# Combine weights on one engine, a block table in four rounds, and fewer gathers before the second attention

### What is the reference?

```python
x = x + tanh(g_xattn[0]) * xattn0(layernorm(x), ctx)
# _L0_ffn_ref(layernorm(x)), T = 4096 tokens, E = 64 experts, I = 88
scores = sigmoid(x @ gate_w.T)
topk_idx = top 8 of (scores + bias), inside the 4 best of 8 groups
topk_w = take_along_axis(scores, topk_idx, axis=1)
topk_w = topk_w / (sum(topk_w, axis=-1) + 1e-20) * 2.5
out = sum over the 8 chosen of topk_w * (silu(x @ Wg.T) * (x @ Wu.T) @ Wd.T)  +  shared(x)
x = x + tanh(g_ffn[0]) * out
# then the second attention (layer 1) and its mixture of 8 experts, 2 per token
```

### What does the change do?

The subtraction on GpSimd goes; VectorE makes the picks by three operations of its own (compare, multiply, sum), behind two of every three batches of the first half. The block table's four rounds stand behind shared batches 0 to 3, and the keys' shift moves to batches 8 to 11. The first half's additions stand behind every fourth batch from the 58th on, ten of 16 tiles; the other six go into the first steps of the second attention. GpSimd gathers 112 sets of rows instead of 128 before that attention and then twelve per step instead of ten.

```diff
-PICK_AT = 4
 SHIFT_AT = HRTB + 4
-COMBINE_AT = HRTB + 8
+COMBINE_AT = HRTB + 10
+SPACING = 4
+SOONER = (HRTB - 10 + SPACING - 1) // SPACING
+TABLES_AT = 0
+FIRST_GATHERS = 14 * TOPK0
+LATER = 6
+FIRST_SHIFT = 8
 EARLY = 5
...
 # tensor engine
-            def block_tables():
+            def block_tables(part):
...
             def experts():
                 pe.wait_ge(s_wexp, N_EXP)
-                pe.wait_ge(s_tab, 4)
...
                     pe.wait_ge(b_xtc, n + 1)
+                    if m == 0:
+                        pe.wait_ge(s_tab, HALVES + 1)
...
                 def turn_hidden(n):
                     pe.wait_ge(b_h, 2 * n + 2)
+                    if n == TABLES_AT + 1:
+                        pe.wait_ge(s_nb, 1)
+                    if n == TABLES_AT + 2:
+                        pe.wait_ge(s_nb, 4 + 2 * HALVES)
+                    if TABLES_AT + 3 <= n < TABLES_AT + 5:
+                        pe.wait_ge(s_tab, n - TABLES_AT)
...
                     down(n)
+                    if TABLES_AT <= n < TABLES_AT + 4:
+                        block_tables(n - TABLES_AT)
...
             attention(0)
-            block_tables()
             experts()
...
 # vector engine, second attention
-                        for i in range(HTILES):
-                            if combined_at[i] == j: combine(HTILES + i)
-
-                combined_at = [1 + ((i + 1) * TOPK0 + 2 * EARLY - 1) // (2 * EARLY) for i in range(HTILES)]
+                        for t in range(SOONER, TILES):
+                            if combined_at[t] == j: combine(t)
+
+                reused_at = [((t + 4) * TOPK0 - FIRST_GATHERS) // (2 * LATER) for t in range(TILES)]
+                combined_at = [(t - SOONER) // 2 if t < HTILES else min(reused_at[t], t // 2) - 1 for t in range(TILES)]
...
 # vector engine, experts
-                def sum_picks(t):
+                def pick_weights(t):
                     found = junk[:, t % 2, :, :]
-                    dve.wait_ge(s_pick, t + 1)
-                    dve.scalar_tensor_tensor(found, found, 0.0, wst[:, t, :].unsqueeze(1).to_broadcast([P, TOPK0, E0]),
-                                             ALU.is_equal, ALU.mult).then_inc(s_wk, 1)
-                    dve.wait_ge(s_wk, t * 2 + 1)
+                    if t > 1:
+                        dve.wait_ge(s_wk, (t - 1) * 3)
+                    dve.tensor_tensor(found, key[:, t, :].unsqueeze(1).to_broadcast([P, TOPK0, E0]),
+                                      top8p[:, t, :].unsqueeze(2).to_broadcast([P, TOPK0, E0]), ALU.is_equal).then_inc(s_wk, 1)
+                    dve.wait_ge(s_wk, t * 3 + 1)
+                    dve.tensor_tensor(found, found, wst[:, t, :].unsqueeze(1).to_broadcast([P, TOPK0, E0]), ALU.mult).then_inc(s_wk, 1)
+                    dve.wait_ge(s_wk, t * 3 + 2)
                     dve.tensor_reduce(wk[:, t, :], found, AX.X, ALU.add).then_inc(s_wk, 1)
...
                     if m < 0:
                         add_shared(n)
-                    if 2 <= n < 6:
-                        shift_keys(0, n - 2)
+                    if TABLES_AT <= n < TABLES_AT + 4:
+                        block_tables(n - TABLES_AT)
+                    if FIRST_SHIFT <= n < FIRST_SHIFT + 4:
+                        shift_keys(0, n - FIRST_SHIFT)
...
-                    if 0 <= m - PICK_AT < 2 * HTILES and (m - PICK_AT) % 2 == 0:
-                        sum_picks((m - PICK_AT) // 2)
-                    if 0 <= m - PICK_AT - 2 * HTILES < HTILES:
-                        sum_picks(m - PICK_AT - HTILES)
-                    if m == PICK_AT + 2 * HTILES - 1:
+                    if 0 <= m < HRTB and m % 3 < 2:
+                        pick_weights(m // 3 * 2 + m % 3)
+                    if m == HRTB // 2:
                         scale_weights(0)
-                    if m == PICK_AT + 3 * HTILES:
+                    if m == HRTB:
                         scale_weights(1)
-                    if m >= COMBINE_AT and (m - COMBINE_AT) % 3 == 0:
-                        combine((m - COMBINE_AT) // 3)
-                for t in range((RTB - 1 - COMBINE_AT) // 3 + 1, HTILES):
-                    combine(t)
+                    if m >= COMBINE_AT and (m - COMBINE_AT) % SPACING == 0:
+                        combine((m - COMBINE_AT) // SPACING)
...
 # GpSimd
-            def pick_weights(t):
-                if t > 1:
-                    pool.wait_ge(s_wk, (t - 1) * 2)
-                pool.tensor_tensor(junk[:, t % 2, :, :], key[:, t, :].unsqueeze(1).to_broadcast([P, TOPK0, E0]),
-                                   top8p[:, t, :].unsqueeze(2).to_broadcast([P, TOPK0, E0]), ALU.subtract).then_inc(s_pick, 1)
...
-            picked = 0
-            while sent < TILES * TOPK0:
-                sent = scatter_some(TOPK0, GROUPS)
-                if picked < HTILES:
-                    pick_weights(picked)
-                    picked += 1
-            for t in range(picked, TILES):
-                pick_weights(t)
-            for i in range(HTILES * TOPK0):
+            for i in range(sent, TILES * TOPK0):
+                scatter(i)
+            for i in range(FIRST_GATHERS):
                 gather(i)
-            pool.wait_ge(s_wk, TILES * 2)
-            fetched = HTILES * TOPK0
+            fetched = FIRST_GATHERS
...
-                        for i in range(fetched, min(fetched + EARLY, TILES * TOPK0)):
+                        for i in range(fetched, min(fetched + LATER, TILES * TOPK0)):
                             gather(i)
-                        fetched += EARLY
+                        fetched += LATER
```

More of the change, by code:

```diff
@@ L316, in build @@
         s_mask, s_cum, s_rank, s_key, s_slot = sem("masked"), sem("summed"), sem("ranked"), sem("keyed"), sem("slotted")
-        s_shift, s_pick, s_wk, s_norm, s_comb = sem("keys_shifted"), sem("picks_made"), sem("weights_picked"), sem("weights_scaled"), sem("combined")
+        s_shift, s_wk, s_norm, s_comb = sem("keys_shifted"), sem("weights_picked"), sem("weights_scaled"), sem("combined")
         s_x = [sem(f"x_loaded{i}") for i in range(4)]
@@ new lines, in block_tables @@
+            def block_tables(part):
+                if part == 0:
+                    pe.wait_ge(s_cum, GROUPS)
+                    pe.wait_ge(s_key, GROUPS)
+                    for h in range(HALVES):
+                        mm = pe.matmul(w2[0:E0, h:h + 1], total[:, h, :], ones[:, 0:1], start=True, stop=True, skip_group_check=True)
+                elif part == 1:
+                    pe.wait_ge(s_nb, 4 + HALVES)
+                    pe.matmul(w2[0:E0, 4:4 + HALVES], blk[0:E0, B_LE:B_LE + E0], nblk[0:E0, 2, :], start=True, stop=True, skip_group_check=True)
+                    for h in range(HALVES):
+                        mm = pe.matmul(w2[:, 128 + h * E0:128 + (h + 1) * E0], nblkP[:, h, :], blk[0:E0, B_LT:B_BASE], start=True, stop=True, skip_group_check=True)
+                elif part == 2:
+                    pe.wait_ge(s_nb, 4 + 2 * HALVES)
+                    mm = pe.matmul(w2[0:1, 0:HALVES * BLOCKS], one[0:E0, 0:1], work2[0:E0, 0, 0:HALVES * BLOCKS], start=True, stop=True, skip_group_check=True)
+                else:
+                    pe.wait_ge(s_tab, HALVES + 1)
+                    for h in range(HALVES):
+                        mm = pe.matmul(w2[0:1, h * BLOCKS:(h + 1) * BLOCKS], nblk[0:E0, 3, h:h + 1], work2[0:E0, 0, h * BLOCKS:(h + 1) * BLOCKS],
+                                       start=True, stop=True, skip_group_check=True)
@@ L1378, in late_tables @@
                                              ALU.mult, ALU.add).then_inc(l_tab, 1)
[L1380 to L1399, removed]
@@ new lines, in block_tables @@
+            def block_tables(part):
+                dve.wait_ge(s_cnt, part + 1)
+                if part == 0:
+                    dve.tensor_scalar(nblk[0:E0, 0, :], w2[0:E0, 0:HALVES], P / 2 - 0.5, 1.0 / P, ALU.add, ALU.mult).then_inc(s_nb, 1)
+                    dve.wait_ge(s_nb, 1)
+                    dve.tensor_scalar(nblk[0:E0, 1, :], nblk[0:E0, 0, :], ROUND, None, ALU.add).then_inc(s_nb, 1)
+                    dve.wait_ge(s_nb, 2)
+                    dve.tensor_scalar(nblk[0:E0, 2, :], nblk[0:E0, 1, :], -ROUND, None, ALU.add).then_inc(s_nb, 1)
+                    dve.wait_ge(s_nb, 3)
+                    for h in range(HALVES):
+                        dve.tensor_copy(nblkP[:, h, :], nblk[0:E0, 2, h:h + 1].to_broadcast([E0, P])).then_inc(s_nb, 1)
+                    dve.tensor_scalar(nblk[0:E0, 3, :], nblk[0:E0, 2, :], -float(P * D), float(CAP * D), ALU.mult, ALU.add).then_inc(s_nb, 1)
+                elif part == 1:
+                    dve.scalar_tensor_tensor(shift_row[:].rearrange("p h e -> p (h e)"), w2[:, 128:128 + HALVES * E0], float(P), blk[:, B_SHIFT:B_END],
+                                             ALU.mult, ALU.add).then_inc(s_shift, 1)
+                    for h in range(HALVES):
```

(16 more changed lines are left out.)

### Where does the old version spend its time?

One profiled execution on the slowest core, in us unless ns is written; L12 is line 12 of the kernel. 1 busy time (PEld: TensorE's weight loads), 2 busy tenths in 40 slices (PEclk: granted clock), 3 DMA queues, 4 the chain that ended last, 5 costly groups with the idle time before them and its releaser, 6 DMA issues.

```text
span 1665.1 us, 28093 instructions
## 1 busy us (share of the span) xinstructions
PE 1205.8 (72%) x8918; PEld 999.4 (60%) x8918; DVE 724.6 (44%) x2590; ACT 605.6 (36%) x1497; POOL 704.8 (42%) x781
## 2 busy tenths in 40 slices
PE   4878687786198666796567676477898987699870
PEld 3655455555078555695566675255676665599870
DVE  4564454535364223384343344235554553333332
ACT  3643343422034222262233332344444433366540
POOL 1033434436603675526344442655545445401426
PEclk9987776755598777797787787576655555699985
DMA  6333532301133334364344443222211111122322
GB/s 168 85 87 82 175 107 64 110 25 35 60 104 112 113 119 119 111 176 122 102 131 120 113 133 108 84 78 72 71 40 41 53 36 52 43 76 79 96 70 69
DMA packets 251184, 151.49 MB, mean 91 GB/s; under 512 B 56178, under 2 KB 236578, under 8 KB 251042
## 3 DMA queue, kind: packets, MB, share of 16 engines
q1 hardware_dynamic: 164706, 68.91, 15.1%
q0 software_dynamic: 20480, 41.98, 8.6%
q10 hardware_dynamic: 65856, 38.81, 7.9%
HBM read 77.24 MB, written 72.35 MB: 90 GB/s over the span
## 4 chain that ended last, share of the span: by engine, by line
PE 51%; issue 14%; DVE 13%; another core or an unknown queue 12%; POOL 5%; ACT 4%; DMA 1%; SPq 0%; POOLq 0%; DVEq 0%; ACTq 0%
PE bank L736 7%; PE bank L804 4%; PE bank L794 4%; PE bank L552 4%; PE bank L565 4%; PE bank L758 4%; DVE x L1497 4%; PE bank L530 3%; PE bank L745 3%; PE bank L581 2%; PE bank L620 2%; PE bank L619 2%; PE bank L720 2%; POOL late_rows L1620 2%
## 5 line engine op out<-in xcount | busy, mean ns | idle before, releaser
L1578 POOL DMA_INDIRECT expert_rows<-xn2T,slot x256 | 248.3, 970 | 85.5 <-issue 79.8
L736 PE MATMUL bank<-wexp,arena 128*128 x768 | 170.0, 376 | 37.9 <-issue 23.4
L1593 POOL DMA_INDIRECT xn2T<-expert_results,slot x128 | 121.2, 947 | 138.4 <-DVE x L1497 103.0
L736 PEld LDWEIGHTS bank<-wexp,arena 128*128 128x128 f32 x768 | 144.6, 231 | 49.0 <-issue 45.9
L1625 POOL TENSOR_SCALAR ve<-mv 128x2 f32<-128x2 f32 (+1 forms) x52 | 11.7, 225 | 352.5 <-DVE mv L1124 238.8
L758 PE MATMUL bank<-wexp,arena 88*128 x768 | 119.8, 306 | 47.0 <-DVE arena L1416 42.6
L967 ACT ACTIVATE arena<-bank 128x176 f32<-128x176 f32 x224 | 70.0, 317 | 225.6 <-remote 90.2
L872 ACT ACTIVATE work<-bank 128x512 f32<-128x512 f32 x128 | 76.5, 597 | 202.4 <-PE bank L552 148.8
L1416 DVE COPY arena<-bank 88x512 f32<-88x512 f32 x112 | 76.6, 684 | 167.6 <-remote 109.7
L1593 POOL DMA_INDIRECT late_rows<-expert_results,slot x128 | 124.0, 969 | 56.4 <-issue 35.3
L1408 DVE TENSOR_TENSOR arena<-arena,bank 128x176 f32<-128x176 f32 x224 | 73.5, 336 | 157.8 <-issue 87.1
(11 more groups left out here) (205 smaller groups left out, 2394.4 us busy)
## 6 DMA issues: line engine op xcount, KB each, us to landing
arena<-expert_rows SPq DMA_DIRECT2D x384, 64.0 KB
expert_results<-arena ACTq DMA_DIRECT2D x96, 256.0 KB
expert_rows<-zero SPq DMA_DIRECT2D x288, 64.0 KB
arena<-in_ctxT ACTq DMA_DIRECT2D x32, 256.0 KB
expert_rows<-xn2T,slot POOLq DMA_INDIRECT x320
xg<-expert_rows SPq DMA_DIRECT2D x80, 64.0 KB
expert_results<-yb ACTq DMA_DIRECT2D x20, 256.0 KB
wx<-in_mix SPq DMA_DIRECT2D x16, 256.0 KB
```

The source lines that it names most:

```text
L736: mm = pe.matmul(out[:, b * 2 * I0:(b + 1) * 2 * I0], xgT[:, n % 2, 2 * h + b, :], wflat[:, bass.ds(offsets[m][2 * h + b], 2 * I0)], start ...
L1578: pool.indirect_dma_start(xs, bass.IndirectOffsetOnAxis(ap=slot[:, t, k:k + 1], axis=0), xn2all[:, t, :].bitcast(I32), None).then_inc(s_sc ...
L1593: pool.indirect_dma_start(yg[h][:, t // 2 % 2, t % 2, k, :].bitcast(I32), None, ys, bass.IndirectOffsetOnAxis(ap=slot[:, t, k:k + 1], axis ...
```

### What were the times without the change?

| | before |
|---|---|
| median of 3 runs | 1667.46 us (1666.64 to 1675.38) |
| the profiled execution | 1666.88 us, span 1665.1 us |
| mean granted clock of TensorE over the span | 0.738 |
| busy in the span | PE 72%, PEld 60%, DVE 44%, ACT 36%, POOL 42% |
| chain of waits, by engine | PE 51%, issue 14%, DVE 13%, "another core or an unknown queue" 12%, POOL 5% |
| one pick operation on VectorE (L1447, 128x512) | 684 ns |
| one addition of `combine` (L1497, 128x128) | 351 ns |

### What did the forecast say?

The prediction took GpSimd's indirect DMA, more than any engine, to bound the routed batches. Savings of 35, 8, 15 and 6 us against losses of 7 and 10 summed to minus 47 us, 1620 us; it predicted 1618 us, 1592 to 1648 us.

### Faster or slower?

Run time went up by 2.8%.

| | before | changed |
|---|---|---|
| median | 1668.95 us (1662.64 to 1691.39, 10 runs) | 1719.23 us (1701.60 to 1724.68, 10 runs) |
| ratio | | 1.0277 (95% interval 1.0234 to 1.0321) |
| span of the profiled execution | 1665.1 us | 1716.7 us |
| mean granted clock of TensorE | 0.738 | 0.730 |

The kernel became slower by 50 us. The first three lines are the changed kernel's busy time by stretch, for the stretches of the earlier trace rows; the columns are those told there.

The account below looks back on a forecast made before the run.

Parts of the forecast that it names:

- Indirect DMAs, not an engine, set the routed batches' pace: Routed expert batches: GpSimd's indirect DMA bounds them, about 0.9 us of expert time per scatter, about 1 us per gather.
- Some 38 scatters fall under the shared batches: Shared batches, which load no rows: GpSimd, no longer held by picks, scatters straight on there; minus 35 us.
- The table's rounds between shared batches: Block table's 16 us move between shared batches; their chain still stops batches for about half; minus 8 us.
- Sixteen gathers and the last additions out of the expert stage: Expert stage: sixteen gathers leave it, minus 15 us, and the additions behind the last batch, minus 6 us.
- The third pick operation: VectorE, nearly full in the dense batches: one more pick operation of 0.7 us for 32 tiles; plus 7 us.
- The second attention: Second attention gets 17 us of additions and 16 more gathers, partly hidden as VectorE has free time; plus 10 us.
- The strongest way to slower: Indirect DMAs cost 1 us anywhere, delaying zeroing, first row loads and second attention; about 1680 us; chance of slower 0.05.

### Why was the prediction wrong?

The measured time is 1719.23 us for 1668.95, ratio 1.0277, where 1618 us was forecast. The main cause: without the picks on GpSimd its last scatters of the first mixture run in one unbroken series of indirect DMAs, and while that lasts (to 582.5 us) what TensorE finishes is taken up by ScalarE and VectorE only 8 to 52 us later. Only two of 16 shared batches got through from 456 to 590 us, and the first routed batch started at 641.2 us instead of 505.8. With the scatters put back into groups of eight that wait for VectorE's picks, and nothing else changed, the ratio to the kernel before was 1.0044; with the unbroken run put behind the shared batches it was 1.0235, in the same set of runs.

Point by point:

- Indirect DMAs, not an engine, set the routed batches' pace, at 0.9 to 1 us of expert time each. For scatters in groups the runs bear this out: put back into groups in the changed kernel, 101 of GpSimd's instructions let 21 batches through in 170 us, 1.0 us each at 3.2 us a batch. For an unbroken run the size was too small: with the run behind the shared batches, 126 scatters took 162 us and let four routed batches of 3.2 us through, about 1.2 us of expert time each.
- "Some 38 scatters fall under the shared batches, which load no rows: minus 35 us." This step failed. It took the cost for one of the row loads, so that a stage without loads would hide the scatters. The changed kernel's shared batches stopped all the same, and so did those beside scatters that carry an eighth of the bytes (TensorE busy 17.81 of 134 us for 17.57). At the first gather the changed kernel was 42 us behind (805.1 for 763.2 us), where the forecast's terms up to there (35 and 8 saved, 7 lost) put it 36 us ahead.
- The kernel before held the warning, in a row that the prediction doesn't use. Beside the gathers, from 760 to 1090 us, VectorE's copies of what TensorE had turned (L1416, a hand-off with no row load in it) waited 70.5 us in 12 waits, the longest 21.1 us:

```profile
DVE arena L1416 <- remote: 70.5, 12, 21.1
```

- The picks kept GpSimd idle for some 73 us, all the shared batches among them, and that was read as waste. It was what kept these batches free: one engine waiting for another was acting as a pacer.
- The table's rounds between shared batches, minus 8: not settled. With the picks moved alone the ratio was 1.0173, with the table's rounds and other places for the picks 1.0183, both under the late signals. In the two kernels with scatters in groups, 58 and 66 us passed from TensorE's first gate product for a shared batch to VectorE's copy for the first routed batch, the rounds included; before, it was 52 us, with the table's 16 us ahead of it. That is 2 to 10 us less, but both kernels stay above the time of before, with ratios of 1.0044 and 1.0093.
- Sixteen gathers and the last additions out of the expert stage, minus 21: right. From the first gather to the first norm statistic of the second attention it took 254 us for 281.
- The third pick operation, plus 7: right in size. Where GpSimd issues nothing, batches went from 3.05 us (from copy to copy; the forecast's 3.2 for the kernel before is 64 us divided by 20) to 3.2 us, over 48 batches 7 us.
- The second attention, plus 10: mis-sized. From its first to its last norm statistic it took 362 us for 320, plus 42. The forecast counted VectorE's free time. With the gathers and additions put back where they were it took 323 to 325 us. That the gathers count there too, by late signals as in the expert stage, is likely and was not shown apart from the additions.
- The sum by the traces: 42 at the first gather, less 27 to the second attention, plus 42 in it, less 5 behind it, is 52, the difference of the spans.

The strongest way to slower was named: an indirect DMA that costs its time wherever it runs, 1680 us. In that it was right, but it had the delay come through the zeroing and the first row loads, and the runs show it in TensorE's signals; it was priced some 40 us too low. It was given 5 in 100 because the 50 us in which GpSimd stood idle were taken for room.

The Trainium skill says on the page "SBUF — State Buffer", in the section "Who interferes with whom", that of the engines only VectorE and GpSimd can block each other, over a port pair that they share, and that TensorE and ScalarE never wait on anyone. The trace does not contradict this for SBUF's ports, but the rule can't explain it: ScalarE read gate products 14 us after TensorE had made them, and VectorE ran a single operation, of 0.69 us, in between. Which path inside the chip holds up TensorE's signals no run here shows.

### What carries over to other kernels?

Count indirect DMAs as time taken from every stage that needs TensorE's signals while they are issued back to back, in stages without transfers of their own too. Before a wait that idles GpSimd is removed, ask what it was holding back; groups of eight with a wait on the consumers' progress made 1.6 to 1.9% of difference against one run, with the same DMAs. When an idle engine is about to be filled, read from a stretch where it already runs what the others do there, idle times without a named cause included.

### What was not expected of the hardware?

- In an unbroken run of GpSimd's indirect DMAs (128 rows each, one per 1.26 us) TensorE's signals are seen 8 to 52 us late by ScalarE and VectorE. Signals of ScalarE and VectorE, to each other and to TensorE, arrive within 0.1 us in the same stretch (from 460 us on).
- The late signals are seen in the order in which TensorE gave them and, but for one, 5.6 us or a multiple of it apart (461.44, 472.64, 478.24, 483.83; then 511.14, 516.74, 527.94, 533.54 us); with the run put behind the shared batches 11.2 us apart (535.47, 546.67, 557.87, 569.07 us). What sets this step no run here shows.
- It lasts beyond the run: the last scatter was issued at 582.5 us, and TensorE's signals were quick again from about 599 us.
- It does not depend on the bytes: 64 bytes a row or 512, the same 134 us with TensorE busy for 17.8 and 17.6 us.
- SyncE's own issues stretch too: 64 zeroing DMAs took 165.40 us beside the run and 39.11 us where no scatter ran beside them.
